# A six-stage transformer stack in one kernel: the narrow layer's tail in 34 steps for 50, and GpSimd applies four of the six layer norms

## The edit

`T_LAG` goes from 13 to 11 and the offset `SH` of the tail from 15 to 9, so that the tail starts six steps earlier behind its batch's first step. Within the tail the steps are packed: the last transpose of sub-block 0 stands at offset 34 for 50, and the four feed-forward units stand on consecutive steps, with gate, up, SiLU and product in one step. `WIDE_AT`, `WIDE_FROM` and `WIDE_READY` come 21 steps earlier. For sub-blocks 0, 1, 2 and 4 (`POOL_APPLIES`) GpSimd does the scaling of the layer norm behind its own power, and VectorE's `ln_apply` returns at once. Every operation is kept. Parts of the diff that only renumber steps of the same kind are left out.

```diff
--- before.py
+++ after.py
@@ -51,8 +51,8 @@
 UW = 12
 N_P, N_PT = 4, 3
 N_E = 4
-T_LAG = 13
-SH = T_LAG + 2
+T_LAG = 11
+SH = T_LAG - 2
 EARLY = (0, 3, 15, 27)
 KQ, KT = 3 * HD, 3 * HD + 1
 
@@ -379,12 +379,12 @@
 
 
         FIRST_STEP = -13
-        WIDE_AT = 67 + SH
-        WIDE_FROM = 83 + SH
-        WIDE_READY = 89 + SH
+        WIDE_AT = 52 + SH
+        WIDE_FROM = 68 + SH
+        WIDE_READY = 74 + SH
         STEPS_END = {0: WIDE_FROM + 34 if stop > 3 else WIDE_READY, 4: (B - 1) * UN + 23 + SH}
         FRONT_STEPS = 24
-        LAST_AT = {0: 50 + SH, 4: 20 + SH}
+        LAST_AT = {0: 34 + SH, 4: 19 + SH}
 
         def tasks(sub, s):
 
@@ -402,7 +402,7 @@
 
         def f_unit(o, at):
 
-            return (o - at) // 2 if 0 <= o - at < 8 and (o - at) % 2 == 0 else None
+            return o - at if 0 <= o - at < 4 else None
 
         PASSES = [(0, 0), (1, 0), (0, 1)]
 
@@ -470,6 +470,7 @@
                 n = WIDE_N[what, m]
                 eng.wait_ge(sems[n % 2], gk(3, g, n) - 7)
 
+        POOL_APPLIES = (0, 1, 2, 4)
         LN_STEPS = [3, 3, 3, 3, 3, 3]
 
         block = ctx.enter_context(nc.Block())
...
@@ -686,10 +687,10 @@
 
             def feed_forward(b, o):
 
-                if o == 34:
+                if o == 26:
                     pe.wait_ge(f_step, 10 * b + 10)
                     transpose_batch(xn, "qT", b)
-                for at, which in ((36, "gate"), (37, "up")):
+                for at, which in ((27, "gate"), (27, "up")):
                     k = f_unit(o, at)
                     if k is not None:
                         if k == 0:
@@ -702,15 +703,15 @@
                                           sgu[:, 0 if which == "gate" else 1, c, (k % 2) * 512:(k % 2 + 1) * 512],
                                           start=c == 0, stop=c == 1)
                         a.then_inc(gfull[n], 1)
-                k = f_unit(o, 39)
+                k = f_unit(o, 28)
                 if k is not None:
                     result(pe, "up", b, k)
                     bank, n = take("prT", b, k)
                     for w in range(4):
                         a = pe.transpose(bank[:, w * P:(w + 1) * P], pr[:, k % 2, w * P:(w + 1) * P], ident[:, :])
                     a.then_inc(gfull[n], 1)
-                if o in (43, 47):
-                    q = (o - 43) // 4
+                if o in (30, 32):
+                    q = (o - 30) // 2
                     pe.wait_ge(signs, 6)
                     for k in (2 * q, 2 * q + 1):
                         result(pe, "prT", b, k)
@@ -750,11 +751,11 @@
                     if o == 5:
                         project_values(sub, b)
                     for half in range(2):
-                        if o == 6 * half + 7:
+                        if o == 6 * half + 6:
                             turn_max(sub, b, half)
-                        if o == T_LAG + 6 * half + 9:
+                        if o == T_LAG + 6 * half + 7:
                             turn_out(sub, b, half)
-                    if o == SH + 15:
+                    if o == SH + 16:
                         for half in range(2):
                             result(pe, "oT", sub, b, half)
                         pe.wait_ge(n_inv, 2 * half_at(sub, b, 1) + 2)
@@ -800,7 +801,7 @@
                             pe.wait_ge(copied.sem, copied.done(G * UW - 1))
                             pe.wait_ge(oread.sem, oread.done(G * 8 - 1))
                         turned_scores(sub, *at)
-                    at = pair(sub, s - T_LAG - 6)
+                    at = pair(sub, s - T_LAG - 5)
                     if at is not None and at[1] % 3 == 0:
                         weighted_values(sub, at[0], at[1] // 3)
                     if sub == 0 and stop > 3 and s >= WIDE_FROM:
@@ -1125,6 +1126,12 @@
 
                 pool.wait_ge(ln_step[sub], (b + 1) * LN_STEPS[sub])
                 pool.tensor_tensor(rstd[:, b, :], veps[:, b, :], mhalf[:, 0:2], ALU.pow).then_inc(ln_rstd[sub], 1)
+                if sub in POOL_APPLIES:
+                    pool.wait_ge(ln_rstd[sub], b + 1)
+                    for q in range(2):
+                        a = pool.tensor_scalar(X[:, 2 * b + q, :], X[:, 2 * b + q, :], mv[:, b, q, 0:1], rstd[:, b, q:q + 1],
+                                               ALU.subtract, ALU.mult)
+                    a.then_inc(x_done[sub], 1)
 
             def low_piece(piece, n, high_done, low_done):
 
@@ -1170,24 +1177,24 @@
                         xb = X[:, 2 * b:2 * b + 2, :]
                         pool.tensor_tensor(xb, xb, bout[:, :].unsqueeze(1).broadcast_to([P, 2, D]),
                                            ALU.add).then_inc(x_biased, 1)
-                    if sub == 0 and o == 52 + SH and stop > 3:
+                    if sub == 0 and o == 36 + SH and stop > 3:
                         low_activations(0, b, xt_wide)
                     o -= SH
-                    if o == 18:
+                    if o == 17:
                         ln_root(sub, b)
-                    if sub == 4 and o == 22 and stop > 5:
+                    if sub == 4 and o == 21 and stop > 5:
                         low_activations(4, b, XTr)
                     if sub == 0 and stop > 1:
-                        if o == 26:
+                        if o == 21:
                             pool.wait_ge(x1_step, 8 * b + 3)
                             pool.tensor_tensor(xrs[:, :], xve[:, :], mhalf[:, 0:2], ALU.pow).then_inc(x1_rstd, 1)
-                        if o == 29:
+                        if o == 23:
                             ln_root(1, b)
                     if sub == 0 and stop > 2:
-                        if o == 31:
+                        if o == 24:
                             pool.wait_ge(f_step, 10 * b + 3)
                             pool.tensor_tensor(frs[:, :], fve[:, :], mhalf[:, 0:2], ALU.pow).then_inc(f_rstd, 1)
-                        if o == 48:
+                        if o == 32:
                             ln_root(2, b)
                 if sub == 0 and stop > 3 and 54 <= s < 59:
                     low_piece(W_PIECES[s - 54], s - 54, w_hi, w_lo)
...
@@ -1362,7 +1369,7 @@
                     bank, n = full(act, "gate", b, k)
                     act.activation(sg[:, k % 2, :], bank[:, :], ACT.Silu,
                                    scale=finv[:, k // 2:k // 2 + 1]).then_inc(gread[n], 1)
-                k = f_unit(o, 40)
+                k = f_unit(o, 28)
                 if k is not None:
                     if k >= 2 or b > 0:
                         full(act, "down", *((b, 0) if k >= 2 else (b - 1, 1)))
...
@@ -1411,7 +1418,7 @@
                         copy_xT(b, "last", sub, b)
                     if o == LAST_AT[sub] + 2 and stop > (3 if sub == 0 else 5):
                         if sub == 0 and b == 0:
-                            act.wait_ge(n_turn.sem, n_turn.done(B * PAIRS - 1))
+                            act.wait_ge(n_turn.sem, n_turn.done((B - 1) * PAIRS - 1))
                         result(act, "last", sub, b)
                         bs = slice(b * S, (b + 1) * S)
                         act.activation((xt_wide if sub == 0 else XTr)[:, 0, :, bs], XT[:, :, bs],
@@ -1420,8 +1427,8 @@
                     silu_half(0, 0)
                 if sub == 4 and stop > 5 and s == 57 + SH:
                     hidden_high(0, 0)
-                if sub == 0 and stop > 2 and 30 <= s < 36:
-                    sign_weights(s - 30)
+                if sub == 0 and stop > 2 and 24 <= s < 30:
+                    sign_weights(s - 24)
                 if sub == 0 and stop > 3 and 53 <= s < 58:
                     if s == 53:
                         act.wait_ge(ld["wqk"], 32)
@@ -1613,6 +1620,8 @@
 
             def ln_apply(sub, b):
 
+                if sub in POOL_APPLIES:
+                    return
                 dve.wait_ge(ln_rstd[sub], b + 1)
                 for q in range(2):
                     a = dve.tensor_scalar(X[:, 2 * b + q, :], X[:, 2 * b + q, :], mv[:, b, q, 0:1], rstd[:, b, q:q + 1],
...
@@ -1703,12 +1712,12 @@
                     a.then_inc(x1_step, 1)
                     dve.wait_ge(x1_step, at + 8)
                     ln_stats(1, b)
-                if o == 30:
+                if o == 24:
                     ln_apply(1, b)
 
             def feed_forward(b, o):
                 at = 10 * b
-                if o == 31:
+                if o == 24:
                     dve.wait_ge(x_done[1], b + 1)
                     if b > 0:
                         dve.wait_ge(f_step, at)
@@ -1721,7 +1730,7 @@
                     a.then_inc(f_step, 1)
                     dve.wait_ge(f_step, at + 2)
                     dve.tensor_scalar(fve[:, :], fmv[:, :, 1], EPS_F, None, ALU.add).then_inc(f_step, 1)
-                if o == 32:
+                if o == 25:
                     dve.wait_ge(f_rstd, b + 1)
                     for q in range(2):
```

(52 more changed lines are left out.)

## What the kernel has to compute

```python
x = _layernorm(x + _L0_attn_ref(x, ...))    # 0: causal attention, 16 heads of 16 ("narrow")
x = _layernorm(x + _L0_xattn_ref(x, ...))   # 1: gated softmax against a 64-wide context
x = _layernorm(x + _L0_ffn_ref(x, ...))     # 2: feed-forward with sign weights
x = _layernorm(x + _L1_attn_ref(x, ...))    # 3: causal attention, 4 groups of 4 heads of 128 ("wide")
x = _layernorm(x + _L1_xattn_ref(x, ...))   # 4: causal cross-attention, 16 heads of 16 ("narrow")
x = _layernorm(x + _L1_ffn_ref(x, ...))     # 5: mixture of 16 experts, top 4, and a shared one

def _L0_xattn_ref(p, k_v, W_k, b_k, ln_gamma, ln_beta):
    kv = k_v @ W_k.T + b_k
    out = jnp.einsum('bij,bjd->bid', p, kv)
    sim = jnp.einsum('bid,bjd->bij', out, kv) * 256 ** -0.5
    sim = (sim - mu) * jax.lax.rsqrt(var + 1e-6) * ln_gamma + ln_beta
    return jax.nn.softmax(sim, axis=-1)

def _L0_ffn_ref(x, W_g, W_u, W_d):
    xq = activation_quant(rms_norm(x))       # rounded to -128..127 by the row's largest value
    p = jax.nn.silu(ternary_matmul(xq, W_g)) * ternary_matmul(xq, W_u)
    return ternary_matmul(p, W_d)            # ternary_matmul(x, w) = x @ sign(w).T
```

## Where the time went without the edit

| | |
|---|---|
| median of 3 runs | 799.33 us (797.03 to 807.71) |
| profiled execution, time | 796.11 us |
| profiled execution, span | 794.1 us |
| mean granted TensorE clock | 0.911 |
| PE busy | 670.3 us (84%) |
| DVE busy | 445.7 us (56%) |
| ACT busy | 279.7 us (35%) |
| POOL busy | 190.8 us (24%) |

### Profiler output for the unedited kernel

How to read it: one execution, slowest core, us unless ns; L and a number is a source line. 1 busy time by engine, 2 the same in 40 slices (tenths; PEclk the granted TensorE clock), 3 DMA queues, 4 the chain that set the end, 5 groups by cost and what they waited for, 6 DMA issues and landing times. The chain is left out here.

```text
span 794.1 us, 12779 instructions
## 1 busy us (share of the span) xinstructions
PE 670.3 (84%) x4418; PEld 531.6 (67%) x4454; DVE 445.7 (56%) x971; ACT 279.7 (35%) x639; POOL 190.8 (24%) x226
## 2 busy tenths in 40 slices
PE   6579897675688999998998998488988699999993
PEld 5346554454366889887887887255555588888882
DVE  1243576667766554654653564333562367777777
ACT  3023644743415351550460442012344422222220
POOL 4011001211102340540450432111210123343421
PEclk9579998798799999999999999655998989999997
DMA  6996700000000100110110001863530001111101
GB/s 195 209 302 165 180 16 1 8 27 1 0 1 1 28 17 28 38 35 1 37 39 0 1 2 47 211 142 80 121 81 3 0 10 51 40 59 40 40 20 53
DMA packets 36892, 46.23 MB, mean 58 GB/s; under 512 B 4336, under 2 KB 28784, under 8 KB 36848
## 3 DMA queue, kind: packets, MB, share of 16 engines
q1 hardware_dynamic: 36336, 45.52, 21.5%
q10 hardware_dynamic: 512, 0.13, 0.1%
HBM read 31.81 MB, written 13.63 MB: 57 GB/s over the span
## 5 line engine op out<-in xcount | busy, mean ns | idle before, releaser
L1547 DVE TENSOR_REDUCE nmx<-pS 128x4 f32<-128x1024 f32 (+1 forms) x48 | 58.7, 1224 | 110.0 <-PE pS L520 109.9
L1278 ACT ACTIVATE pbuf<-pTO 128x1024 f32<-128x1024 f32 x48 | 49.1, 1023 | 110.5 <-PE pTO L540 110.4
L1121 POOL TENSOR_TENSOR pbuf<-pbuf,rinv 128x512 f32<-128x512 f32 x48 | 49.9, 1040 | 150.2 <-DVE rinv L1590 150.2
L1268 ACT ACTIVATE pbuf<-pS,nmax 128x128 f32<-128x128 f32 (+1 forms) x128 | 52.3, 417 | 92.5 <-DVE nmax L1584 92.4
L1127 POOL TENSOR_TENSOR rstd<-veps,mhalf 128x2 f32<-128x2 f32 x24 | 16.7, 697 | 209.7 <-DVE veps L1612 209.7
L1385 ACT ACTIVATE sg<-pS 128x512 f32<-128x512 f32 x34 | 20.3, 597 | 103.6 <-PE pTO L733 52.2
L920 PEld LDWEIGHTS pG<-wr,hid 128*128 128x128 f32 x408 | 53.3, 191 | 5.0 <-issue 2.5
L1960 DVE SCALAR_TENSOR_TENSOR X<-pG,cwe,X 128x256 f32<-128x256 f32 x136 | 56.2, 476 | 0.0
L920 PE MATMUL pG<-wr,hid 128*128 128x256 f32 x408 | 54.4, 283 | 2.2 <-DVE X L1960 2.2
L873 PE MATMUL pG<-stk,qr 128*128 128x512 f32 x192 | 51.5, 407 | 5.3 <-DVE prT L1763 3.2
L733 PE MATMUL pS<-XTr,wr 128*128 128x512 f32 x204 | 54.2, 402 | 0.0
(11 more groups left out here) (200 smaller groups left out, 1419.1 us busy)
## 6 DMA issues: line engine op xcount, KB each, us to landing
stk<-qk_stacks SPq DMA_DIRECT2D x64, 192.0 KB, 4.6
wqkv<-in_wexp SPq DMA_DIRECT2D x17, 384.0 KB, 3.0
qk_stacks<-kr SPq DMA_DIRECT2D x8, 512.0 KB, 4.6
qk_stacks<-qr SPq DMA_DIRECT2D x8, 512.0 KB, 4.1
ww<-in_wwide SPq DMA_DIRECT2D x8, 512.0 KB, 3.6
qk_stacks<-kr SPq DMA_DIRECT2D x8, 256.0 KB, 3.3
qk_stacks<-qr SPq DMA_DIRECT2D x8, 256.0 KB, 2.6
X<-in_x SPq DMA_DIRECT2D x4, 256.0 KB, 2.8
```

The costliest lines, as they stand in the source:

```text
L1121: pool.tensor_tensor(v, v, rinv[:, u % N_P, 0:n].unsqueeze(2).broadcast_to(list(v.shape)), ALU.mult).then_inc(normed.sem, 1)
L1268: e = act.activation(dst[:, h, :], src[:, h, :], ACT.Exp, bias=nmax[:, u % N_P, h:h + 1], accum_out=rsum[:, u % N_P, h:h + 1])
L1278: act.activation(pexp[:, n % N_E, :, :], pTT[:, :, :], ACT.Exp).then_inc(n_exp.sem, 1)
L1547: dve.reduce_max(dst, pSS[:, :, :].rearrange("p e (h k) -> p e h k", h=4 if kind == "first" else 2), AX.X, negate=True).then_inc(n_max.sem, 1)
```

## Measured

Slower: a run takes 8.1% more time than it did.

The changed kernel takes 860.76 us (859.48 to 863.64 in 4 runs) where the kernel before took 798.18 us beside it (794.37 to 807.71). The ratio is 1.0806, with a 95% interval of 1.0752 to 1.0861: 8% slower, 62.6 us. The prediction had 781 us, faster.

The account below looks back on a forecast made before the run. The change was taken to act on the narrow layer's overlap with its tail and the fourth sub-block's drain: 15 + 1 + 4, less about 2 for contention, 18 us off 799.3, so 781 us, range 764 to 797.

Parts of the forecast that it names:

- a shorter last tail: Narrow layer, before the first wide unit: the last batch's tail, nearly alone, takes about 50 us, so 15 us less.
- norms on GpSimd: Layer norm scalings moved off VectorE, 0.74 us per batch, 12 us in all; GpSimd similar or longer; 1 us of gain.
- a shorter drain of sub-block 4: Fourth sub-block's drain, 604 to 632 us: six steps fewer are worth about 4 us.
- contention: Deduction of about 2 us from the summed gains.
- The extra work that has to be done before the last batch's tail: Before the last batch's first norm: about one tail more of work, nearly cancelled by the earlier start.
- idle time: VectorE busy 11.3 and 15.0, TensorE 14.9 and 13.0 of 20 us: room for the extra work, but not much.
- a start some 15 us earlier: First tail starts some 15 us earlier by the shorter lag, leaving the last batch's first norm 0 to 8 us earlier.
- strongest counter-case: In-order engines stall inside steps, TensorE's clock falls, three batches each lose 7 us: 802, up to 816 us; slower 0.08.

## Looking back

### Why the prediction was wrong

**What was forecast.** The prediction was 781 us against 799, from a shorter last tail (15 us), norms on GpSimd (1 us) and a shorter drain of sub-block 4 (4 us), with 2 us off for contention. The extra work that has to be done before the last batch's tail was to be taken up by idle time and by a start some 15 us earlier. Measured were 860.8 us against 798.2, 62.6 us slower.

**The main cause.** The packed order itself, the closer steps of the attention and of the tail, cost 4.7% (38 to 40 us) of the 8.1%, as the changed kernel still lost that much with its scalings put back on VectorE. More than half of it, 3.1% (25 to 31 us), is one chain of operations, the feed-forward's normalisation and rounding. The slower scalings on GpSimd are the other 3.4% (17 to 27 us). The packed order turns latencies into standing time of whole engines.

**The step that failed.** The prediction said that idle time in the middle and a start some 15 us earlier would take up one more tail of work, so that the last batch's first norm would come 0 to 8 us earlier. The start came only 6.8 us earlier (87.5 us for 94.3), and the three cycles of a batch behind it took 151.1 us for 94.6. So that norm came at 238.7 us for 188.8, 50 us later. In the kernel before a tail was spread over 32 steps, a batch began every 12, and two to three batches were in it at once; between the moments, the scaling, the row maximum and the rounding of one batch, TensorE's queue held other batches' work. In the packed kernel those stand in two steps, and TensorE's transpose of the rounded rows comes right behind. The timeline of the changed kernel for the second batch, TensorE and then VectorE:

```profile
164.81 0.79 PE L541 MATMUL pTO<-stk 49*128 49x256 f32 x4
171.29 1.12 PE L607 MATMUL pG<-ident,xn 128*128 128x128 f32 x4 [5.68 <-DVE xn L1754]
```

```profile
161.69 0.17 DVE L1619 TENSOR_SCALAR veps<-mv 128x2 f32<-128x2 f32 x1
165.20 0.75 DVE L1725 BATCH_NORM_STATS2 fst<-X 128x6 f32<-128x256 f32 x2 [3.34 <-POOL X L1132]
...
167.48 1.45 DVE L1736 TENSOR_SCALAR xn<-X,fmv,frs 128x256 f32<-128x256 f32 x2
168.97 0.69 DVE L1740 TENSOR_REDUCE amax<-xn 128x2 f32<-128x512 f32 x1
...
170.16 0.61 DVE L1751 TENSOR_SCALAR xn<-xn,fsc 128x256 f32<-128x256 f32 x2
170.81 0.43 DVE L1754 TENSOR_SCALAR xn<-xn 128x512 f32<-128x512 f32 x1
```

TensorE has nothing it may do for 5.68 us, while VectorE waits 3.34 us for GpSimd's scaling and then works down a chain in which nearly every operation needs the one before. The next pair of heads' scores stand behind the transpose in TensorE's queue, and so VectorE, too, lacks the maxima it could take meanwhile, but for one at 166.34 us. For the last batch, in the changed kernel with the scalings on VectorE, the gap is 14.03 us, the softmax and the norm ahead of the chain among it:

```profile
255.11 0.60 PE L607 MATMUL pG<-ident,X 128*128 128x128 f32 x4
269.74 1.11 PE L607 MATMUL pG<-ident,xn 128*128 128x128 f32 x4 [14.03 <-DVE xn L1754]
```

That this chain costs more in the packed order is shown by runs. With the scalings on VectorE, the changed (packed) kernel took 843.7 us (ratio to the kernel before 1.047); with that chain left out as well it took 813.1 us (1.017). The same chain left out of the kernel before changed 799.4 to 797.1 us (0.998). So one chain of 4.1 us of VectorE's work for each batch costs 31 us by the medians and 25 us by the ratios in the packed order, and 2 us in the spread one: two fifths to half of the 62.6 us, because of where it stands. A batch's cycle fell from 50.9 to 42.7 us when the chain was left out of the packed order. The Trainium skill, page "PSUM — Partial Sum Buffer", section "Engine vs sequencer instructions", states that ScalarE's, VectorE's and GpSimd's queues are strict FIFO and that matmuls start and complete in program order; the trace agrees: after 164.81 us no matmul of another batch runs ahead of the waiting transpose.

**The clock added to it.** In the stretch from 75 us to the first unit of the wide layer the changed kernel's loss is mostly standing time of TensorE (36.4 of 39.5 us). With the scalings on VectorE it is 23.7 us of standing time and 13.6 us of the same matmuls taking longer, at a granted clock of 0.77 for 0.90. In sub-block 4 it is mostly the clock: 16.1 of 22.8 us are the same matmuls taking longer, at 0.72 for 0.81. Of the 28.8 us between this first stretch with and without the rounding chain (217.0 and 188.2 us, scalings on VectorE), 15.4 us were TensorE standing still and 13.4 us were the same matmuls taking longer, at a granted clock of 0.77 for 0.88. The prediction had named the falling clock as a risk and priced it, with all stalls, at 21 to 35 us above its forecast. The mechanism of its strongest counter-case, stalls inside a step and a falling clock, was right; what came was 80 us above the forecast, more than twice as much. The Trainium skill, page "TensorE: Matmul & The Clock Gate", Part 1, tells that the throttled state is the default and activity releases it; the rows agree in direction, with 0.58 in the 20 us that hold the 5.68 us gap and 1.00 in the next.

**The scalings on GpSimd.** Forecast was 1 us of gain. All forms of the operation, before on VectorE and after on GpSimd (durations ns, least, median, most):

```profile
L1618 DVE TENSOR_SCALAR X<-X,mv,rstd x48: 400/408/1450, 95.4 to 791.1; 128x256 f32<-128x256 f32 x48
```

```profile
L1132 POOL TENSOR_SCALAR X<-X,mv,rstd x32: 1222/1226/1229, 88.3 to 694.5; 128x256 f32<-128x256 f32 x32
```

One scaling of 128x256 takes 1226 ns for 408 ns, and it stands in the chain of every norm. Alone in the kernel before, the move took the time from 803.5 to 823.4 us (ratio 1.018, interval 1.007 to 1.030); taken back in the changed kernel it gave 17 us by the medians and 27 us by the ratios. In sub-block 4 its four norms cost 14 to 15 us, where the four pairs of scalings are 6.8 us slower by the two timelines (2.44 for 0.74 us a pair). In the kernel before with this move alone, 3.6 of these 14.1 us were TensorE standing still and 10.5 us the same matmuls taking longer, at a granted clock of 0.77 for 0.81. In the first stretch the move cost 14.5 us in the kernel before and only 2.2 us in the packed one, where 12.7 us more of standing time came with 10.5 us less of busy time of the same matmuls, at 0.81 for 0.77; why the clock went that way was not found. The term was wrong in sign: the prediction said that GpSimd needs a similar or longer time in the same chain, but priced that below what VectorE gains, and VectorE had idle time already.

**Sub-block 4.** Forecast was 4 us of gain from six steps fewer. With the closer steps of the narrow attention in sub-block 4 alone, the kernel before took 809.0 us for 803.5 (ratio 1.006, interval 1.002 to 1.011), slightly slower, so this term, too, had the wrong sign. The reading, argued and not tested by itself, is that steps are places in a queue and not time, so taking some out of the list shortens nothing if what they separated needs the time.

**What was right.** The last tail, nearly alone, was put at about 50 us. From its batch's first to its third norm it takes 51.9 us (238.66 to 290.55 us), where it took 65.2 us. But the first three tails take 60.6, 68.9 and 64.1 us (78.9, 85.2 and 84.0 us in the kernel before), and they overlap much less than they did. From the first to the third norm of a batch were 30 steps and are 15, and a batch begins every 12, so 2.5 tails were under way at a time and 1.25 are. The mean of the first three tails divided by these numbers gives 33 us for a batch's cycle in the kernel before, where 31.5 us were measured, and 52 us in the changed one, where 50.4 us were. So a batch now waits for the latency of most of a tail, whatever the engines' shares of busy time say: the steps in between were halved, and a tail became only a fifth to a quarter shorter. This reading is argued from the two traces; what was shown by a run is the price of one of the tail's chains.

**What stays open.** With the scalings on VectorE and without the chain, the packed kernel is still 1.7% slower than the kernel before, and 16 us slower than the kernel before without the chain (813.1 for 797.1 us). In the profiled executions of these two, 13.6 us of it lie in the stretch from 75 us to the first wide unit (188.2 us for 174.6 us). How this is shared between the closer steps of the narrow attention and the rest of the packed tail was not tried. Putting the weighted values of the changed kernel one step later again did not help (873.1 us).

### What to carry to other kernels

In a kernel of in-order engines, idle time of an engine is room only for work that can stand in the queue ahead of the wait. Before packing a pipeline, add up the latency of one item's chain and divide by the number of items in flight: if that is more than the engines' work for one item, the cycle is set by latency, and fewer items in flight make it longer. Here 65 us of a tail at 1.25 in flight gave a cycle of some 50 us, with no engine busy all through it. Moving an operation to a less busy engine pays only off the chain; on it, the duration on the new engine is what counts (1226 ns for 408 ns here).

### What was not expected of the hardware

- GpSimd's two-operation scaling of 128x256 in float32 takes 1226 ns, three times VectorE's 408 ns, and nearly as long as its own subtraction of two 128x512 operands (1.27 us), which has twice the elements, while its plain cast of 128x512 takes 0.61 us. The Trainium skill, page "GPSIMD Engine Reference", section 4.1, sends elementwise work to VectorE and calls one-input operations on GpSimd roughly line-rate; for this one, with one tensor input, the trace does not agree, and the measurement decides.
- With the rounding chain in the packed order, 15 us more of TensorE's standing time came with 13 us more of busy time for the same matmuls (152.3 us for 138.9, at a granted clock of 0.77 for 0.88), so that here the waits cost nearly twice their length. It is no rule: with the scalings on GpSimd, 13 us more of standing time came with 10 us less of busy time (141.8 us for 152.3, at 0.81 for 0.77).
